# Local attention layers of a fused network: other PSUM banks for scores and outputs, another order of the slots, and inverse norms and rotated sums on other engines

**Profiler page.** How to read it: one execution, slowest core, us unless ns; L and a number is a source line. 1 busy time by engine, 2 the same in 40 slices (tenths; PEclk the granted TensorE clock), 3 DMA queues, 4 the chain that set the end, 5 groups by cost and what they waited for, 6 DMA issues and landing times.

```text
span 2531.7 us, 98074 instructions
## 1 busy us (share of the span) xinstructions
PE 2408.6 (95%) x36438; PEld 1706.3 (67%) x36442; DVE 1997.2 (79%) x4388; ACT 1885.1 (74%) x6630; POOL 1765.9 (70%) x1605
## 2 busy tenths in 40 slices
PE   7999888979999999999999999999999999899999
PEld 6888555546666666667666666666667666478874
DVE  5555699978888888888888888888888888566544
ACT  4777799868888888888888888888888888533323
POOL 1888887488888888888888888888888888222200
PEclk9999999989999999999999999999999999899999
DMA  4000200021112111211112111211121111100000
GB/s 123 15 15 15 51 14 13 10 84 36 33 33 66 38 36 34 59 41 42 33 42 59 42 33 34 64 38 40 33 54 47 41 33 34 33 1 1 1 1 17
DMA packets 177877, 91.06 MB, mean 36 GB/s; under 512 B 40974, under 2 KB 174329, under 8 KB 177409
## 3 DMA queue, kind: packets, MB, share of 16 engines
q1 hardware_dynamic: 168574, 80.42, 11.8%
q0 software_dynamic: 8192, 4.21, 1.2%
q10 hardware_dynamic: 642, 0.15, 0.0%
HBM read 30.57 MB, written 3.76 MB: 14 GB/s over the span
## 4 chain that ended last, share of the span: by engine, by line
PE 82%; DVE 10%; issue 5%; POOL 2%; ACT 1%; SPq 0%; DMA 0%; DVEq 0%; POOLq 0%; ACTq 0%
PE bank L1197 13%; PE bank L1214 9%; PE scores L1249 7%; PE bank L1260 7%; PE bank L1204 6%; PE scores L1231 6%; PE bank L1186 3%; PE bank L1292 3%; PE bank L1310 2%; PE bank L639 2%; PE bank L1301 2%; PE scores L1225 2%; DVE rg_prod L1011 2%; PE scores L671 2%; PE bank L1934 1%
## 5 line engine op out<-in xcount | busy, mean ns | idle before, releaser
L1636 POOL TENSOR_TENSOR rs<-ssc,neg_half 128x8 f32<-128x8 f32 x384 | 643.9, 1677 | 39.0 <-DVE ssc L1456 39.0
L1626 POOL TENSOR_TENSOR t_pair<-qn_pair,tabs 128x512 f32<-128x512 f32 x384 | 489.1, 1274 | 12.2 <-DVE qn_pair L1444 11.6
L1564 ACT ACTIVATE pr<-scores,negmax 128x64 f32<-128x64 f32 x1536 | 461.6, 313 | 47.8 <-DVE negmax L1464 23.1
L1616 POOL TENSOR_TENSOR pr<-pr,rec 128x256 f32<-128x256 f32 x384 | 235.4, 613 | 282.4 <-DVE rec L1436 282.4
L1197 PE MATMUL bank<-wqk,xs 128*128 128x512 f32 x768 | 404.1, 608 | 10.9 <-DVE qn_pair L1444 9.8
L1564 ACT ACTIVATION_READ_ACCUMULATOR pr<-scores,negmax 128x1 f32 x1536 | 311.5, 203 | 0.0
L1083 POOL DMA_INDIRECT rg_win<-rg_images,share_down x256 | 256.5, 1002 | 71.2 <-issue 54.9
L1452 DVE TENSOR_REDUCE ss<-sq 128x8 f32<-128x512 f32 x384 | 261.1, 680 | 34.0 <-ACT sq L1587 33.1
L1444 DVE TENSOR_TENSOR qn_pair<-bank,rs 128x512 f32<-128x512 f32 x384 | 257.5, 671 | 27.0 <-POOL rs L1636 26.8
L1555 ACT COPY vt<-bank 128x256 f32<-128x256 f32 x361 | 135.2, 374 | 186.6 <-issue 186.3
L1417 DVE TENSOR_TENSOR qr_pair<-t_pair 128x512 f32<-128x512 f32 x384 | 266.0, 693 | 0.3 <-issue 0.2
(11 more groups left out here) (313 smaller groups left out, 5501.6 us busy)
## 6 DMA issues: line engine op xcount, KB each, us to landing
rg_prod<-vt SPq DMA_DIRECT2D x1536, 32.0 KB, 1.9
wqk<-in_L_ffn_Wqkv SPq DMA_DIRECT2D x20, 256.0 KB
rg_win<-rg_images,share_down POOLq DMA_INDIRECT x256
wv<-in_L_ffn_Wqkv SPq DMA_DIRECT2D x20, 128.0 KB
wo<-in_L_ffn_Wo SPq DMA_DIRECT2D x20, 128.0 KB
w<-in_L_ffn_W SPq DMA_DIRECT2D x6, 341.0 KB
rg_images<-rg_prod SPq DMA_DIRECT2D x1, 1625.0 KB, 8.0
ZT<-in_x SPq DMA_DIRECT2D x4, 256.0 KB, 4.0
```

The lines of the kernel that those rows point to most:

```text
L1564: ex = act.activation(pr[t % 2][:, h * BAND:(h + 1) * BAND], sl_ps[:, h // 2, h % 2 * BAND:(h % 2 + 1) * BAND], ACT.Exp, bias=negmax[t % 2 ...
L1626: pool.tensor_tensor(t2[t % 2][:, :].rearrange("p (i h f e) -> p i h f e", i=2, h=GH, f=2), qn[t % 2][:, :].rearrange("p (i h f e) -> p i ...
L1636: pool.tensor_tensor(rs[t % 2][:, :], ssc[t % 2][:, :], neg_half[:, 0:8], ALU.pow)\
```

**Timings so far.**

| what | value |
|---|---|
| median of 3 runs | 2533.12 us (2529.82 to 2533.23) |
| the profiled execution | 2533.52 us, its span 2531.7 us |
| TensorE matmuls busy over the span | 2408.6 us, 95% |
| VectorE / ScalarE / GpSimd busy | 1997.2 us / 1885.1 us / 1765.9 us |
| share of the chain that ended last | PE 82%, DVE 10%, issue 5%, POOL 2%, ACT 1% |
| the add of the two rotary products, on VectorE (L1417) | 384 times 693 ns |
| the copy of the values, on ScalarE (L1555) | 361 times 374 ns |
| the add of a finished projection to the state, on VectorE (L1408), in 800 to 1600 us | 46 times 286 ns |

**Task.**

```python
def attn_layer(x, Wqkv, qs, ksc, Wo):
    q, k, v = split_heads(x @ Wqkv)                     # 16 heads of 64
    q, k = l2norm(q) * qs, l2norm(k) * ksc
    q = q * cos * scale + rotate_half(q) * sin * scale
    k = k * cos / scale + rotate_half(k) * sin / scale
    return merge(local_attention(q, k, v)) @ Wo         # softmax over a band of 64 keys
def ffn_layer(x, g, bln, W1, b1, W2, b2):
    a, gate = jnp.split((layernorm(x) * g + bln) @ W1 + b1, 2, -1)
    return a * jax.nn.gelu(gate, approximate=False) @ W2 + b2
for i in range(6):
    x = attn_layer(shift_tokens(x), ...) + x
    x = ffn_layer(shift_tokens(x), ...) + x
```

**Patch.**

- PSUM: the outputs of attention move out of the banks of the scores, into halves of the two banks of values and of transposed probabilities (`moves`); the probabilities and the projection now share the other bank.
- The order in a slot of TensorE: queries, projection, values, turned queries, turned probabilities, feed-forward, scores, attention.
- The projection of each tick (three ticks at once in the slot of the Gelus, none in the two before) is a PSUM group of its own, added to the state by VectorE in the same slot: about once a tick instead of once in four.
- The inverse norm is exp(-0.5 ln x) by two ScalarE activations on 128x8, with GpSimd's power only for one tick in 16, and a table that holds both functions is loaded after each Gelu.
- GpSimd adds the two rotary products, one slot earlier than VectorE did; VectorE takes the copy of the values from ScalarE, with four buffers in place of three.
- Feed-forward weights are asked for two slots later, and the other weight loads are shifted by a slot.

```diff
-L_QKV, L_ROPE, L_COS, L_SUM, L_TURN, L_SCORE, L_V, L_MOVE, L_EXP, L_PROB, L_PROJ = 1, 2, 3, 4, 5, 6, 5, 6, 7, 8, 9
-FFN_FIRST, FFN_EVERY = TICKS // NCH + L_PROJ, TICKS // NCH
+L_QKV, L_ROPE, L_COS, L_SUM, L_TURN, L_V, L_SCORE, L_EXP, L_PROB, L_OUT, L_PROJ = 1, 2, 3, 3, 4, 4, 5, 6, 7, 8, 9
+FFN_FIRST, FFN_EVERY = 25, TICKS // NCH
...
-LOAD_UP, LOAD_DOWN = 17, 20
-LATER = {0: (1, 2), 1: (2, 1), 8: (10, 0), 9: (10, 1)}
+LOAD_UP, LOAD_DOWN = 19, 22
...
-        bank = [ctx.enter_context(nc.psum_tensor(f"bank{i}", [P, 512], F32)) for i in range(6)]
+        bank = [ctx.enter_context(nc.psum_tensor(f"bank{i}", [P, 512], F32)) for i in range(4)]
+        moves = ctx.enter_context(nc.psum_tensor("moves", [P, 2, 512], F32))
+        bank += [moves[:, i, :] for i in range(2)]
...
-        vl_ps, pTl_ps, yl_ps = bank[4][:, 0:GV], bank[4][:, GV:GV + GB], bank[5][:, 0:P]
-        sl_ps, ol_ps = scores[:, :, 0:P], scores[:, :, P:2 * P]
+        vl_ps, pTl_ps, yl_ps = bank[4][:, 0:GV], bank[5][:, 0:GB], bank[5][:, GB + P:GB + 2 * P]
+        sl_ps, ol_ps = scores[:, :, 0:P], moves[:, :, GB:GB + P]
...
+        def projected_in(u):
+
+            step = ffn_step(u)[1]
+            if step in (F_GELU - 2, F_GELU - 1):
+                return ()
+            return [t for t in range(u - L_PROJ - (2 if step == F_GELU else 0), u - L_PROJ + 1) if live(t)]
+
+        def added_by(u):
+
+            while not projected_in(u) and u > 0:
+                u -= 1
+            return B + max([0] + [t + 1 for t in projected_in(u)])
+
+        def until(t):
+
+            return TICKS + min(max(t, 0), LOCAL)
...
-                pe.wait_ge(a.v_moved, TICKS + min(u - 1 - L_V, LOCAL - 1) + 1)
+                pe.wait_ge(a.oT_moved, until(u - L_PROB))
+                pe.wait_ge(a.added, added_by(u))
...
-            def project(t):
-                l, b, g = t // TICKS, t // GROUPS, t % GROUPS
-                pe.wait_ge(a.oT_moved, TICKS + t + 1)
+            def project(ts, u):
+                l, b, g = ts[-1] // TICKS, ts[-1] // GROUPS, ts[-1] % GROUPS
+                pe.wait_ge(a.oT_moved, until(u - L_PROB))
+                pe.wait_ge(a.pT_moved, until(u - L_PROB))
                 pe.wait_ge(s.wo_loaded, 32 + (64 * (l - 1) + 16 * (g + 1) if l else 0))
-                if g == 0:
-                    pe.wait_ge(a.added, B + b)
-                for c in range(2):
-                    mm = pe.matmul(yl_ps, wo[:, 2 * g + c, :], oT[b % 2][:, (2 * g + c) * P:(2 * g + c + 1) * P],
-                                   start=(g == 0 and c == 0), stop=(g == GROUPS - 1 and c == 1))
-                mm.then_inc(a.y_ready, 1)
-
-            def score(t, u):
+                pe.wait_ge(a.added, B + ts[0])
+                for c in range(2 * (ts[0] % GROUPS), 2 * g + 2):
+                    mm = pe.matmul(yl_ps, wo[:, c, :], oT[b % 2][:, c * P:(c + 1) * P],
+                                   start=(c == 2 * (ts[0] % GROUPS)), stop=(c == 2 * g + 1))
+                mm.then_inc(a.y_ready, len(ts))
+
+            def score(t):
...
-                if live(u - 1 - L_PROB):
-                    pe.wait_ge(a.oT_moved, TICKS + u - L_PROB)
...
-                if live(u - L_EXP):
-                    pe.wait_ge(a.exp_ready, TICKS + u - L_EXP + 1)
+                pe.wait_ge(a.v_moved, until(u - L_V + 1))
+                pe.wait_ge(a.added, added_by(u))
...
+            def slot(u):
+                if live(u - L_QKV):
+                    queries(u - L_QKV)
+                if projected_in(u):
+                    project(projected_in(u), u)
                 if live(u - L_V):
-                    values(u - L_V)
+                    values(u - L_V, u)
+                if live(u - L_TURN):
+                    turn_queries(u - L_TURN)
+                if live(u - L_PROB):
+                    turn_probs(u - L_PROB, u)
+                feed_forward(u)
                 if live(u - L_SCORE):
-                    score(u - L_SCORE, u)
+                    score(u - L_SCORE)
                 if live(u - L_PROB):
                     attend(u - L_PROB, u)
-                for t in projections(u, 2):
-                    project(t)
...
-            def add(t):
-                if live(t) and t % GROUPS == GROUPS - 1:
-                    b = t // GROUPS
-                    dve.wait_ge(a.y_ready, B + t + 1)
+            def add(ts):
+                if ts:
+                    b = ts[-1] // GROUPS
+                    dve.wait_ge(a.y_ready, B + ts[-1] + 1)
                     at = slice(b % B * P, (b % B + 1) * P)
-                    dve.tensor_tensor(ZT[:, at], yl_ps, ZT[:, at], ALU.add).then_inc(a.added, 1)
+                    dve.tensor_tensor(ZT[:, at], yl_ps, ZT[:, at], ALU.add).then_inc(a.added, len(ts))
 
...
-            def maximum(t, u):
+            def maximum(t):
                 if live(t):
                     dve.wait_ge(a.sc_ready, TICKS + t + 1)
-                    if live(u - L_PROB):
-                        dve.wait_ge(a.o_ready, TICKS + u - L_PROB + 1)
...
+            def v_copy(t):
+                if live(t):
+                    dve.wait_ge(a.v_ready, TICKS + t + 1)
+                    dve.wait_ge(a.o_ready, TICKS + t - 3)
+                    if t >= 4:
+                        dve.wait_ge(a.v_spread[t % 2], 64 * (t // 2 - 1))
+                    dve.tensor_copy(vt[t % GROUPS][:, :], vl_ps).then_inc(a.v_moved, 1)
...
+            def slot(u):
+                feed_forward(u)
+                if bursts(u - 1):
+                    outputs(u - L_OUT)
+                summed(u - L_ROPE)
+                add(projected_in(u))
                 cosines(u - L_COS)
+                v_copy(u - L_V)
+                normed(u - L_ROPE)
                 if bursts(u - 1):
+                    pT_copy(u - L_PROB)
+                inverse(u - L_EXP)
+                if bursts(u) or bursts(u - 1):
+                    qkT_copy(u - L_TURN)
+                maximum(u - L_SCORE)
                 if u % TICKS == TICKS // 2 and u // TICKS + 1 < DEPTH:
                     tables(u // TICKS + 1)
...
+            def inverse_root(t):
+                act.wait_ge(a.clamped, t + 1)
+                if t >= 2:
+                    act.wait_ge(a.normed, t - 1)
+                act.activation(rs[t % 2][:, :], ssc[t % 2][:, :], ACT.Ln).then_inc(a.logged, 1)
+                act.wait_ge(a.logged, LOGS[t])
+                act.activation(rs[t % 2][:, :], rs[t % 2][:, :], ACT.Exp, scale=-0.5).then_inc(a.rs_ready, 1)
+
+            act.preload_act_table_set("natural_log_exp_and_others")
...
+            shifted(0)
+
+            def slot(u):
+                if not bursts(u - 1):
+                    outputs(u - L_OUT)
+                exponentials(u - L_EXP)
+                if (u + 1) % GROUPS == 0:
+                    shifted((u + 1) // GROUPS)
+                if live(u - L_ROPE) and not bursts(u - 1):
+                    inverse_root(u - L_ROPE)
+                pT_copy(u)
+                squares(u - L_QKV)
+                feed_forward(u)
+                if not bursts(u) and not bursts(u - 1):
+                    qkT_copy(u - L_TURN)
...
+            def turned(t):
+                if live(t):
+                    pool.wait_ge(a.roped_c, t + 1)
+                    pool.wait_ge(a.roped_s, t + 1)
+                    if t >= 2:
+                        pool.wait_ge(a.qkT_ready, t - 1)
+                    pool.tensor_tensor(qr[t % 2][:, :], t1[t % 2][:, :], t2[t % 2][:, :], ALU.add)\
+                        .then_inc(a.qr_ready, 1)
+
+            def scaled(t):
+                if live(t):
+                    pool.wait_ge(a.rec_ready, TICKS + t + 1)
+                    p = pr[t % 2][:, 0:GB].rearrange("p (h k) -> p h k", h=GH)
+                    pool.tensor_tensor(p, p, over(rec[t % 2][:, :], [P, GH, BAND], 2), ALU.mult).then_inc(a.p_scaled, 1)
+
...
+            def inverse_norms(t):
                 if live(t):
                     pool.wait_ge(a.clamped, t + 1)
+                    pool.wait_ge(a.normed, t - 1)
                     pool.tensor_tensor(rs[t % 2][:, :], ssc[t % 2][:, :], neg_half[:, 0:8], ALU.pow)\
                         .then_inc(a.rs_ready, 1)
+
+            def slot(u):
+                inverse_deviations(u)
+                sines(u - L_COS)
+                turned(u - L_SUM)
+                scaled(u - L_EXP)
+                if bursts(u):
+                    inverse_norms(u - L_QKV)
```

More of the change, by code:

```diff
@@ L1 @@
 from contextlib import ExitStack
+import itertools
 import numpy as np
@@ L245, in __init__ @@
         self.pT_moved = sem("attn_pT_moved")
+        self.logged = sem("attn_logged")
         self.v_moved = sem("attn_v_moved")
@@ L558, in _ @@
                 if live(t):
-                    near, far = vt[t % 3], vx[t % 2]
+                    near, far = vt[t % GROUPS], vx[t % 2]
                     sp.wait_ge(a.v_moved, TICKS + t + 1)
@@ L579, in _ @@
                         .then_inc(s.wqkv_loaded, 16)
```

(105 more changed lines are left out.)

42 lines of the change are left out of this document (12 added, 30 removed).

**After the run.** Change in run time: +3.9%.

The changed kernel takes 2629.69 us (2624.8 to 2636.35, 8 runs) against 2531.23 us (2529.22 to 2533.23): a ratio of 1.0391 [1.0377, 1.0405], 98 us slower. The forecast was 2493 us, in a range of 2445 to 2555 us.

What follows compares the result with a forecast made beforehand. TensorE was taken as the limit in the local layers: 28 us of open waits plus 40 to 60 us hidden, some 70 to 90 us; half won back, 40 us, gives 2493 us, range 2445 to 2555 us.

Steps and rivals of the forecast that it cites:

- TensorE is the limit, and only its waits can be won: In the local layers TensorE is busy 393.51 of 400 us; only its waits, some 70 to 90 us, can be won.
- the 0.1 us that was forecast: In the local layers, half of TensorE's waits won back: 0.1 us a slot, 40 us.
- The other engines have room, by their mean busy time: Per slot of 4.32 us, expected work: GpSimd 3.2 us, VectorE 3.6 us, ScalarE 3.8 us; VectorE's and ScalarE's room is little.
- the Gelu slots keep their table loads: In the slots of the Gelus the table loads stay; no size was given.
- GpSimd has room for the add: GpSimd, 3.56 us a slot, loses the 1.67 us power and takes an add of at most 1.27 us: 3.2 us.
- The rival that was named: ScalarE's logarithm and exponential, or the state add, hold TensorE up 0.1 us more each slot: about 2570 us; slower 0.25.

**Why the prediction was wrong.**

The forecast was 40 us faster, 2493 us, and the kernel became 98 us slower (2629.69 against 2531.23 us).

**Main cause.** A slot is one step of the pipeline, 4.3 us before. The kernel lays a feed-forward chunk over every 16 slots, and in one of these ScalarE changes its activation table for the Gelus. There the new order makes ScalarE wait for TensorE first. The shift of the next sequence now stands ahead of the Gelus and waits for the product of the values, which stands behind a three-tick projection, and the copy of the probabilities has moved to ScalarE. The table load starts 4.87 us into the slot instead of 2.73 us, and the exponentials behind the second load are late with it: TensorE's scores wait 1.73 us instead of 0.95 us. With these two instructions alone put back, the kernel took 2580.55 us: 49 of the 98 us. Which of the two weighs more was not run; in the trace the shift with its wait is 1.9 us and the copy 0.35 us.

**TensorE's clock belongs to it.** After 1.73 us of waiting the granted clock was 0.67 on average over the next 5.1 us, with a stretch of 0.50 in it, and the queries took 1.86 us instead of 1.12. Slow queries followed 12 of 22 Gelu slots; after waits of 0.95 us (before) or 0.49 us (order put back) there were none. A chunk with them is 1.67 us longer than one without (17.74 against 16.07 us for three slots, 14.53 before), about 20 us in the profiled execution, so the lower clock makes some two fifths of the 49 us and the waits themselves the rest. The page "TensorE: Matmul & The Clock Gate" of the Trainium skill, Part 1, says that the idle state grants 1.2 GHz and the busy one 2.4 GHz; the trace agrees with these two levels (0.50 and 1.00).

**"TensorE is the limit, and only its waits can be won": right.** The number of matmuls is the same, and in slots without feed-forward work the slot fell from 3.93 to 3.73 us on average, more than the 0.1 us that was forecast. The mistake was to lay a gain over all slots: they are not alike. It was had in the 24 slots ahead of the feed-forward work (10.6 us in all), while three slots of each chunk did not change (13.29 and 13.28 us) and a few others carry the 4.84 us by which a chunk of 16 slots grew (69.15 to 73.99 us).

**"The other engines have room, by their mean busy time": the step that failed.** The sums were about right in themselves: 3.2 us a slot were expected on GpSimd, 3.6 on VectorE and 3.8 on ScalarE, and with a mean slot of 4.62 us it was 3.2, 3.7 and 3.6 us. Nobody became overloaded, and the busy share of every engine fell. But a mean over slots says nothing of when an instruction's inputs come. The prediction wrote that the Gelu slots keep their table loads, and put nothing into its sum for them; they were the same loads, 2.1 us later.

**"GpSimd has room for the add": right by its sum, wrong by its neighbours.** The power on 8 columns was replaced by a sum over 512, and GpSimd's product moved to another place of the slot. There VectorE's scale and shift of the layer norm meets it and takes 1264 ns instead of 547 ns; the state add comes late behind it, and TensorE waits 0.94 us for that. With GpSimd held back until it was done it took 546 ns again in all chunks and that slot fell from 5.53 to 4.81 us; but the delay pushed the next product onto VectorE's cosines (1.77 instead of 0.68 us), so that only 6 us were won in all, hardly more than the noise. The page "SBUF — State Buffer" of the Trainium skill, "Who interferes with whom", says that a VectorE instruction with two SBUF inputs contends with a GpSimd instruction that reads SBUF, that one in a two-port mode contends with GpSimd too, and that whoever issues first gets the shared ports for the whole instruction while the other blocks. The cosines have two SBUF inputs; in which mode the scale and shift ran, no run here shows. The trace agrees for the large instructions, in both directions: with the sum back on VectorE, GpSimd's scaling of the probabilities took 970 ns instead of 613 ns. It does not agree for GpSimd's power on 8 columns (1.63 us): the same scale and shift ran beside it before and took 547 ns. So what decides here is not that GpSimd is busy but with what.

**The rival that was named was the wrong one.** It blamed the logarithm and exponential on ScalarE or the state add, 0.1 us in every slot. With the adds cut to a quarter (three quarters of the projections left out of the sum) the kernel took 2615.16 us, 14.5 us less, of which the lengths of the slots explain about 9 us, most of it in one slot of 16. The activations held nothing up: in the changed kernel VectorE stood idle 30.3 us for them over 384 ticks, against 26.8 us for the power before, and the turned queries behind them waited 0.0 us. With the norms back on GpSimd and the sum on VectorE the kernel took 2910.76 us: in this order of the slots GpSimd's power of 1.80 us stands between VectorE's sums and its norms, and VectorE waits 0.9 us for it in each tick.

**What the account leaves.** With the ScalarE order put back, the adds cut and GpSimd kept apart, the kernel took 2547.11 us: 83 of the 98 us are gone, 49 of them by the first part, and 16 us (1.0066 of before) are unexplained by experiment. They are a balance: in this run the 24 slots ahead of the feed-forward work are 10.6 us shorter than before and the stretch with it is 28 us longer. Of these, 1.1 us a chunk, some 24 us, are lost in the first four slots of a chunk. There the trace shows the projection, now at the head of the slot, starting 0.25 us late behind ScalarE's copy of the last outputs in two slots, and the attention waiting 0.34 us for ScalarE's copy of the probabilities in a third, in nearly all chunks: 0.84 of the 1.1 us. That putting these back would win it was not tested. Nor were the PSUM banks, the earlier stages' new bank names, and the later weight loads run by themselves.

**What to carry to other kernels.**

When a pipeline is reordered, follow the fullest slot, not the mean: here it was the one with the table loads, and the question that would have found the loss is what the engine waits for before it starts them. Keep what waits for a neighbour behind the long private work of an engine, not ahead of it. And when work moves between GpSimd and VectorE, ask which instructions will now run at the same time, since their sums of busy time do not show it.

**What the runs showed of the hardware.**

- A VectorE instruction that reads SBUF and starts inside a GpSimd product over 128x512 (1.27 us) ended only 0.28 to 0.55 us behind that product: 1264 ns instead of 547 for a two-scalar instruction that started 0.29 us into it, 1.50 us for the same one 0.06 us into it, 1498 ns on average (752 ns undisturbed) when written with a third operand, 1.77 us instead of 0.68 for the cosines. VectorE's sums of squares, with one SBUF input, ran beside the same product in their usual 0.68 us.
- GpSimd's power on 128x8, though it runs 1.63 us, held nothing up: in the kernel before, 23 scale and shifts beside it took 545 to 549 ns and 162 cosines beside it 681 to 690 ns.
- A GpSimd instruction that starts beside a VectorE one with two SBUF inputs pays likewise: 970 ns instead of 613.
- Behind the table loads of the changed kernel the granted TensorE clock fell in 12 of the 20 chunks in which the scores waited 1.73 us, and it stayed at 1.00 in all 22 of the kernel before, where they waited 0.95 us; where it fell, the queries took up to 2.07 us. With ScalarE's order put back it fell once in the local layers, behind a wait of 1.70 us.
- Two table loads of 1.28 us and three Gelus make a block of 4.3 us on ScalarE. With the block 2.2 us later (4.87 against 2.65 us into the slot, order put back) the three slots around it took 16.07 against 14.73 us at an undisturbed clock: 1.34 us of the delay reached TensorE, and the lower clock added 1.67 us in every second chunk.
